# Neighbour sums of a graph network: 45 spans of 35 runs, seven of them in destination order, in place of 50 spans of 32 runs with four

**Profile.** The page is one execution under the profiler, slowest core; times in us unless marked ns, Lnnn a source line. Parts: engine busy times, 40 slices in busy tenths (PEclk is TensorE's granted clock), DMA queues, the critical chain, the costliest instruction groups (busy, mean ns, idle before and its releaser), DMA issues. The chain is left out here.

```text
span 5703.9 us, 156744 instructions
## 1 busy us (share of the span) xinstructions
PE 5014.8 (88%) x49582; PEld 3406.9 (60%) x49582; DVE 4342.1 (76%) x13427; ACT 2358.2 (41%) x5788; POOL 3024.2 (53%) x3117
## 2 busy tenths in 40 slices
PE   4699889889989898749996999998899995899995
PEld 2455555555555555437774777764577773577773
DVE  7577777777777777779996888875788886788886
ACT  6333333333333333544442444445444444444442
POOL 0576767777676767440001666641566662666661
PEclk9666766766676667557776999999999998999997
DMA  5444444444444444343334443444434445544435
GB/s 168 144 122 115 119 116 117 119 118 117 116 118 116 118 115 119 102 154 89 92 92 130 122 117 114 117 95 129 136 113 117 118 117 141 150 118 118 115 114 159
DMA packets 541998, 688.37 MB, mean 121 GB/s; under 512 B 217072, under 2 KB 427905, under 8 KB 541722
## 3 DMA queue, kind: packets, MB, share of 16 engines
q0 software_dynamic: 140208, 338.71, 21.8%
q1 hardware_dynamic: 401692, 348.45, 21.1%
HBM read 619.25 MB, written 67.52 MB: 120 GB/s over the span
## 5 line engine op out<-in xcount | busy, mean ns | idle before, releaser
L736 POOL DMA_INDIRECT at_kv<-kv_tab,at_idx x1568 | 1537.5, 981 | 600.0 <-issue 454.6
L2246 ACT ACTIVATE ag_msg<-ag_pair 128x768 bf16<-128x768 f32 x1200 | 940.4, 810 | 1312.3 <-PE ag_pair L2176 1211.4
L2185 PE MATMUL ag_sum<-ag_hot,ag_msg 128*128 128x240 bf16 x10800 | 1266.0, 267 | 2.2 <-DVE ag_msg L2115 2.2
L2185 PEld LDWEIGHTS ag_sum<-ag_hot,ag_msg 128*128 128x128 bf16 x10800 | 982.1, 98 | 334.6 <-issue 286.2
L2067 POOL DMA_INDIRECT ag_spill<-g_tab,ag_idx x750 | 733.3, 978 | 634.6 <-PE ag_sum L2185 442.9
L2061 POOL DMA_INDIRECT ag_spill<-g_tab,ag_idx x600 | 587.6, 979 | 761.4 <-DMA ag_idx<-spill_tab 579.3
L2098 DVE TENSOR_SCALAR ag_hot<-iota_win,ag_node 128x240 bf16<-128x240 bf16 x4350 | 896.9, 292 | 0.0
L2176 PE MATMUL ag_pair<-xs,ag_pick 128*32 128x384 bf16 x14400 | 755.9, 330 | 66.5 <-DVE ag_pick L2088 62.7
L2115 DVE CAST ag_msg<-ag_pair 128x768 bf16<-128x768 f32 x600 | 571.9, 953 | 91.6 <-PE ag_pair L2176 89.9
L2176 PEld LDWEIGHTS ag_pair<-xs,ag_pick 128*32 128x32 bf16 x14400 | 301.9, 96 | 325.2 <-issue 149.2
L2088 DVE TENSOR_SCALAR ag_pick<-ag_pick,iota_p 128x1024 bf16<-128x1024 bf16 x450 | 236.3, 525 | 328.4 <-DMA ag_pick<-slot_tab 328.4
(11 more groups left out here) (332 smaller groups left out, 8208.1 us busy)
## 6 DMA issues: line engine op xcount, KB each, us to landing
ag_pick<-slot_tab SPq DMA_DIRECT2D x150, 768.0 KB
rk_hi_bc<-hi_tab SPq DMA_DIRECT2D x50, 896.0 KB
at_attr<-attr SPq DMA_DIRECT2D x196, 128.0 KB
at_qd<-q_tab SPq DMA_DIRECT2D x1568, 12.0 KB
at_kv<-kv_tab,at_idx POOLq DMA_INDIRECT x1568, 2.8
ag_spill<-g_tab,ag_idx POOLq DMA_INDIRECT x1350
tr_dv<-dinv_tab SPq DMA_DIRECT2D x72, 256.0 KB, 3.8
g_tab<-xs SPq DMA_DIRECT2D x48, 384.0 KB
```

Of the source, the lines that this page charges most:

```text
L736: nc.gpsimd.indirect_dma_start(kv[:, s.slot, ch, :], None, env["kv_tab"], bass.IndirectOffsetOnAxis(ap=idx[:, s.slot, ch:ch + 1], axis=0)) ...
L2185: last = nc.tensor.matmul(sum_ps[k][:, 0:WIN], row[:, part * DIM:(part + 1) * DIM], hot[:, k, ch, :], start=first and part == 0, stop=end ...
L2246: nc.scalar.activation(msg[:, p % 4, :, :], pair_ps[p % 3][:, :, 0:3 * DIM], ACT.Copy).then_inc(copied[p], 1)
```

**Starting point.**

| What | Value |
|---|---|
| median of three runs | 5715.21 us |
| profiled execution, its time and its span | 5705.66 us, 5703.9 us |
| busy share of the span: PE, DVE, ACT, POOL | 88%, 76%, 41%, 53% |
| indirect transfers of `aggregate`, spill and tail | 750 and 600 |
| evictions of `rank` (L1865) | 350, that is 7 for a span |
| window 3300 to 3500 us (inside one `aggregate`): PE, DVE, POOL busy | 200.00, 163.23, 121.11 us |
| same window: matmuls, granted clock | 2699, 1.00 |

**Reference program.**

```python
def _gcn_conv(x, W, b, src, dst, norm, num_nodes):
    h = x @ W
    msg = h[src] * norm[:, None]
    out = jax.ops.segment_sum(msg, dst, num_segments=num_nodes)
    return out + b
...
h = jnp.maximum(_layernorm(x, axis=-1), 0.0)
x = x + _L0_gnn_ref(h, edge_index, edge_attr_32, Wq, Wk, Wv, We)
h = jnp.maximum(_layernorm(x, axis=-1), 0.0)
x = x + _L1_gnn_ref(h, edge_index, W1, b1, ...)   # three _gcn_conv
```

**Modification.** Three numbers change. The tail has seven runs instead of four, and its window has 80 nodes instead of 64. So a span has 35 runs, and 200,000 edges need 45 spans; before they needed 49, which was rounded up to an even 50, and the last was all padding. The 28 ranked runs of a span, its 24 slot runs and its five spill runs stay as they were.

```diff
-TAIL_C = 4
+TAIL_C = 7
 WHOLE_C = SPAN_C + TAIL_C
 GATHER_C = TAIL_C + SPILL_C
 REST = 448
 WIN = 240
-TAIL_WIN = 64
+TAIL_WIN = 80
...
-        self.SPANS = -(-n_edges // (2 * WHOLE_C * P)) * 2
+        self.SPANS = -(-n_edges // (WHOLE_C * P))
```

**After the run.** Run time went down by 2.7%.

The changed kernel takes 5555.78 us (median of four runs, 5543.77 to 5561.64) beside 5706.23 us for the kernel before (four runs, 5697.0 to 5722.77): a ratio of 0.9731, 95% interval 0.9698 to 0.9763, some 150 us less. The profiled execution took 5559.84 us and its span is 5558.0 us, 145.9 us under the span of before.

A forecast was written before the change was run, and what follows sets the result against it. GpSimd's gathers were to replace TensorE as the bound in `aggregate`; -94 us in the convolutions, +5 us at their starts and -50 us in `rank` sum to -139 us, or 5576 us, between 5535 and 5630.

The forecast's parts named there:

- The ranking: In `rank`: nothing changes within a span, one span takes 10 us, so five spans fewer save 50 us.
- the bound moves from TensorE to GpSimd: In `aggregate`: GpSimd's twelve gathers need 15.35 us a span, TensorE only 14.9 to 15.0 us, so GpSimd becomes the bound.
- TensorE's wait for the tail's rows: In `aggregate`: TensorE waits some 0.4 us in each span for the rows that the tail gathers bring.
- The convolutions: Three in `aggregate`: 45 spans of 15.4 us are 693 us, 31 us less in each, 94 us in three.
- the span of before: In `aggregate` before the change: one span takes 14.49 us, so 50 spans take 724.5 us in each convolution.
- The 15.4 us of after: In `aggregate` after the change: one span takes 15.4 us, so 45 spans take 693 us.
- The starts of the convolutions: Ahead of each convolution's first tail: three more gathers delay the start; 5 us in all taken off the saving.
- Up to 4 us: At each convolution's start: the most that three more gathers ahead of the first span's tail would cost.
- The way to slower: In `aggregate`: GpSimd waits 2 us a span for indices, spans take 17.4 us, about 5840 us; slower given 0.04.

The follow-up runs named there:

- the run with 46 rows: The changed kernel with six runs in the tail instead of seven, so 46 spans of 34 runs and eleven gathers each; 5572.11 us, ratio 0.9776 to the kernel before.

**Why the prediction was right in its mechanism, and where its sum was off.**

The forecast was 5576 us, between 5535 and 5630; the kernel took 5555.78 us beside 5706.23 us. The saving was forecast as 139 us and measured as 150 us. Of the 20 us between the two times these are 11; the other 9 us come from the time of before, which was 5715.21 us when the forecast was made and is 5706.23 us with a fourth run.

**The main cause.** Five spans fewer: 50 became 45, in the ranking and in each of three convolutions. The ranking, 10.1 us a span, lost 53 us. A convolution lost five spans of 14.57 us, 73 us, and gave back about 36 us because each span that is left takes 0.8 us more, so three of them lost 110 us. The count alone shows the worth of a span: the kernel before with 49 spans in place of 50, and nothing else changed, took 5662.3 us, ratio 0.9915. The span taken out was all padding, and its convolutions and ranking became 55.6 us shorter, as much as a full span is worth.

**That the bound moves from TensorE to GpSimd: right.** The prediction had twelve gathers at 1.28 us, 15.35 us, against 14.9 to 15.0 us for TensorE. Measured were 15.32 us for twelve gathers and 15.37 to 15.40 us a span. With only four tail runs fetched but seven multiplied, the span fell to between 14.98 and 15.02 us and the kernel to 5509.68 us. With seven fetched but only four multiplied, it stayed at 15.37 us and 5550.44 us. TensorE's wait for the tail's rows, forecast as some 0.4 us a span, shows as 9.5 us in the 36 spans from 3150 to 3700 us, 0.26 us each. GpSimd's busy share does not say so by itself. From 3150 to 3650 us of the changed kernel (columns: PE, weight loads, DVE, ACT, POOL busy, clock, DMA share, GB/s):

```profile
3150.00:3650.00 500.00, 490.83 (x6674) 354.26 (x6668) 404.10 (x1470) 204.44 (x261) 380.63 (x392) 1.00 0.45 131
```

GpSimd (POOL) is busy 380.63 of 500 us, 76%, and has no time left, since each 0.98 us of a gather is followed by 0.30 us. TensorE is busy 490.83 us, 98%, and is the one that waits. The busier engine was not the bound. The Trainium skill, "Perfetto Trace Analysis", section "What 'DMA-bound' means", says that a kernel can be bound on the issuing engine's track when that is solid with DMA slices, a time in which descriptors are made and not data moved. The traces agree, but for the 0.30 us between two slices: the gathers follow each other with no other wait while the DMA engines' share is 0.45. The step is not a sign of full DMA engines as far as the rows show, as it was 0.98 and 0.30 us before too, when GpSimd waited 3.2 us in each span; no run here moves fewer bytes with the same twelve issues.

**The convolutions: mis-sized, 94 us forecast and 110 us measured.** The step that failed is the span of before. It was read as 14.49 us from two neighbouring starts of one gather. Averaged over the 49 steps of a whole convolution it is 14.57 to 14.58 us, and 0.08 us over 50 spans and three convolutions are 12 us. The 15.4 us of after held, at 15.38 us on average, which is worth some 3 us more.

**The ranking: 50 us forecast and 53 us measured.** It was read as 10 us a span from the windows; 497.6 us over 49 steps are 10.16 us, so five spans are 51 us. The other 2 us are no part of the change: with the same 45 spans the ranking took 444.8 us here, but 446.7 and 447.3 us in the kernel with four tail runs fetched and the one with four multiplied.

**The starts of the convolutions: 5 us taken off the saving, about 14 us measured.** The first tail cannot be summed before all its gathers have landed. From the first gather to the first tail matmul passed 6.7 us before (3111.0 to 3117.7 us) and 10.7 us after (3063.1 to 3073.8 us), 4.0 us more for three gathers, and 4.2 and 3.9 us more in the other two convolutions. With only four tail runs fetched these times were 6.8, 6.5 and 6.6 us again. "Up to 4 us" was the size; it came in full, three times, and the sum counted it little more than once. That is 12 of the 14 us; the other 2 us lie ahead of the first gathers, and their cause stays open. In the profiled executions -110 - 53 + 14 + 3 (the stretches before the ranking and after the last sum) make the measured -146 us; the forecast had -94 - 50 + 5 = -139 us. Its errors lay both ways and partly cancelled, so the sum came closer than its terms.

**The way to slower: did not occur.** The prediction's danger was that GpSimd, without slack, would wait 2 us a span for its indices. In the changed kernel the idle time ahead of a tail gather is the 0.30 us between gathers. Behind the first gather of each convolution, only five of 942 tail gathers are put down to a wait for indices, and none of these waits is longer than 0.4 us.

**What to carry to other kernels.**

When a loop loses iterations by making each one do more, price the iteration on every engine, and for an engine that issues transfers count the step from start to start (1.28 us here) and not the busy time (0.98 us): an engine shown 76% busy was the bound. Read a period over the whole stage, because an error of 0.08 us in one span was 12 us here. And look at what rounding the iteration count leaves: one span of pure padding in 50 cost 0.85% of the kernel, about a third of the gain.

**What the runs showed of the hardware that was not expected.**

One load came in at very different speeds at different numbers of rows. The destination table is loaded with one row for a span, about 0.8 MB in all. From its issue to the conversion that waits for it passed 8.0 us with 50 rows (2508.9 to 2516.9 us), 8.8 us with 49, 8.2 to 9.2 us with 45 in three kernels, and 19.9 us with 46 (2515.5 to 2535.4 us). In the run with 46 rows the DMA engines were full at first and from 2524 us on nearly idle, while VectorE went on waiting (windows of 3 us: PE, weight loads, DVE, ACT, POOL busy, clock, DMA share, GB/s):

```profile
2518.00:2521.00 3.00, 0.00 (x0) 0.00 (x0) 0.00 (x0) 0.00 (x0) 0.31 (x2) 0.50 1.00 381
...
2527.00:2530.00 3.00, 0.00 (x0) 0.00 (x0) 0.00 (x0) 0.00 (x0) 0.00 (x0) 0.50 0.14 58
2530.00:2533.00 3.00, 0.00 (x0) 0.00 (x0) 0.00 (x0) 0.00 (x0) 0.00 (x0) 0.50 0.12 53
```

A share of 0.12 to 0.14 of 16 engines is about two engines at work. The Trainium skill, "DMA: Bandwidth & Descriptors", section "Why a DMA increments its semaphore by 16 and not by 1", says that a transfer is split over the largest number of engines, up to 16, that divides the slowest dimension of both its sides. By that rule, as an estimate, 46 rows go over two engines, 45 over 15, 49 over seven and 50 over ten; the trace with 46 rows agrees with its share of 0.12 to 0.14. The times of the other three counts, 8.0 to 9.2 us, do not follow these numbers of engines, and no row here shows their split. The changed kernel's 45 spans load about as fast as the 50 of before. No run here loads the same table with the rows cut in another way, so this stays a reading of one load at four row counts.
